# A decoder layer: the tiles of cross-attention and the feed-forward part at other SBUF addresses

## The diff under test

Two empty pieces are put into SBUF, of 24 and of 64 float32 elements in each partition: the first between the row buffers and K/V (`kvT`), the second behind what is held ahead of the tiles of cross-attention and the feed-forward part. No instruction is added or taken out. By remainders by 512 bytes, counted from the start of `acc`:

| tile | before | after |
|---|---|---|
| `acc`, `x1T` (x, high and low), `wq_raw` | 0 | 0 |
| `kvT` (K and V) | 416 | 0 |
| `xwo`, `g`, `u`, `xp`, `xpT`, `xv` | 160 | 0 |
| `wfh`, `wfl` (feed-forward weights) | 0, 320 | 0, 320 |
| the first tiles of the feed-forward part, `x2T` among them | 160 | 0 |

```diff
+LINE_UP = (24, 64)
...
             raw_rows = make_raw_rows(nc, later)
+            sb(later, "rows_end", [P, LINE_UP[0]])
             kvT = sb(later, "kvT", [P, 2 * XKV, B * XL])
             qbias = sb(later, "qbias", [P, B, XPAIRS])
...
-        sb(ctx, "held", [P, HT * D + 2 * KD * FW + RAW_ROWS + 2 * XKV * B * XL + B * XPAIRS])
+        sb(ctx, "held", [P, HT * D + 2 * KD * FW + RAW_ROWS + 2 * XKV * B * XL + B * XPAIRS + sum(LINE_UP)])
```

## What the kernel has to compute

```python
x = layernorm(x + self_attention(x))                       # 4 x 512 x 1024, 32 heads
def cross(query, kv, Wq, bq, Wkv, bkv, Wo, bo):            # 32 heads of 128, 8 K/V heads, 64 context rows
    q = (query @ Wq + bq).reshape(B, L, NKV, G, HDIM)
    k_, v_ = jnp.split(kv @ Wkv + bkv, 2, axis=-1)
    k = k_.reshape(B, Lk, NKV, HDIM)
    v = v_.reshape(B, Lk, NKV, HDIM)
    scores = jnp.einsum('blkgd,bmkd->bkglm', q, k) * scale
    attn = jax.nn.softmax(scores, axis=-1)
    o = jnp.einsum('bkglm,bmkd->blkgd', attn, v).reshape(B, L, NHEAD * HDIM)
    return o @ Wo + bo
x = layernorm(x + cross(x, ctx, ...))
x = layernorm(x + feed_forward(x))                         # base product, gates, 8 experts of rank 16
```

## The kernel as it stood

| | |
|---|---|
| time, median of 3 (lowest, highest) | 2257.2 us (2255.64, 2257.33) |
| the profiled execution's own time, and its span | 2257.31 us, 2255.6 us |
| busy: TensorE, VectorE, ScalarE, GpSimd | 97%, 73%, 49%, 43% of the span |
| mean granted clock of TensorE | 0.992 of full speed |
| matmuls of `L1195` (scores) | 1536 |
| matmuls of `L1225` (probabilities times u) recorded | 1512 |
| matmuls of `L1185` (u) | 384 |

### One profiled run, no edit

One profiled execution on the slowest core, in us unless ns is written; L12 is line 12 of the kernel. 1 busy time (PEld: TensorE's weight loads), 2 busy tenths in 40 slices (PEclk: granted clock), 3 DMA queues, 4 the chain that ended last, 5 costly groups with the idle time before them and its releaser, 6 DMA issues. The chain is left out here.

```text
span 2255.6 us, 39284 instructions
## 1 busy us (share of the span) xinstructions
PE 2198.7 (97%) x12424; PEld 1887.3 (84%) x12424; DVE 1654.7 (73%) x2955; ACT 1094.6 (49%) x2426; POOL 972.6 (43%) x1098
## 2 busy tenths in 40 slices
PE   8999999999999899989999999989999999989997
PEld 7888788888888788988888888878888888879997
DVE  4865499999999644447777777777777777876664
ACT  4211199999999300354444443444444443344342
POOL 4464278888888766212222222212222222232221
PEclk9999989999999999999999999999999999999998
DMA  5444245444444263732122212263122221132111
GB/s 189 150 138 128 94 123 148 119 110 110 109 110 104 96 235 139 261 131 75 57 74 74 74 58 73 75 224 112 57 73 74 74 74 56 61 118 74 74 65 47
DMA packets 132795, 239.06 MB, mean 106 GB/s; under 512 B 49408, under 2 KB 58624, under 8 KB 132736
## 3 DMA queue, kind: packets, MB, share of 16 engines
q1 hardware_dynamic: 126400, 215.22, 30.6%
q10 hardware_dynamic: 6336, 23.07, 2.5%
HBM read 164.82 MB, written 52.43 MB: 96 GB/s over the span
## 5 line engine op out<-in xcount | busy, mean ns | idle before, releaser
L674 POOL TENSOR_TENSOR probs<-probs,share 128x128 f32<-128x128 f32 (+3 forms) x512 | 355.6, 725 | 69.3 <-DVE share L632 69.3
L1391 DVE TENSOR_TENSOR acc<-o_ps,acc 128x512 f32<-128x512 f32 x504 | 334.6, 686 | 67.0 <-PE o_ps L1225 59.5
L1467 POOL TENSOR_TENSOR xp<-xp,xshare 128x512 f32<-128x512 f32 x64 | 66.9, 1046 | 686.4 <-DVE xshare L1380 686.4
L1299 ACT CAST uh<-gu_ps 64x512 fp32r<-64x512 f32 x256 | 148.7, 581 | 296.7 <-PE gu_ps L1185 293.6
L570 ACT ACTIVATE probs<-sc,low 128x128 f32<-128x128 f32 (+3 forms) x512 | 285.6, 605 | 0.0
L1366 DVE TENSOR_TENSOR ul<-gu_ps,uh 64x512 fp32r<-64x512 f32 x256 | 176.2, 688 | 73.0 <-ACT uh L1299 71.2
L636 DVE TENSOR_TENSOR pTl<-tp,pTh 128x512 fp32r<-128x512 f32 (+1 forms) x256 | 208.7, 816 | 7.9 <-ACT pTh L575 2.6
L1195 PE MATMUL s_ps<-x1Th,gh 128*128 128x512 f32 x512 | 206.3, 403 | 2.3 <-DVE x1Tl L1397 2.3
L1225 PE MATMUL o_ps<-uh,xpTh 128*128 128x512 f32 x504 | 206.1, 409 | 2.2 <-DVE acc L1391 2.2
L1195 PE MATMUL s_ps<-x1Tl,gh 128*128 128x512 f32 x512 | 203.2, 397 | 0.0
L1195 PE MATMUL s_ps<-x1Th,gl 128*128 128x512 f32 x512 | 202.4, 395 | 0.0
(11 more groups left out here) (230 smaller groups left out, 5492.4 us busy)
## 6 DMA issues: line engine op xcount, KB each, us to landing
wq_raw<-in_wqT_dram SPq DMA_DIRECT2D x32, 1024.0 KB, 4.9
xwo_raw<-in_xa_wo_dram SPq DMA_DIRECT2D x32, 1024.0 KB, 4.9
qT<-qs SPq DMA_DIRECT2D x384, 64.0 KB, 1.8
x_raw<-in_xT_dram SPq DMA_DIRECT2D x32, 256.0 KB, 3.1
qs<-qk_hi SPq DMA_DIRECT2D x32, 256.0 KB, 2.0
qs<-qk_lo SPq DMA_DIRECT2D x32, 256.0 KB, 2.0
rest<-both SPq DMA_DIRECT2D x64, 128.0 KB, 2.2
attended<-both SPq DMA_DIRECT2D x64, 128.0 KB, 2.3
```

The lines of the kernel that those rows point to most:

```text
L674: nc.gpsimd.tensor_tensor(s, s, share[:, j, q:q + 1].to_broadcast([P, PW[q]]), ALU.mult).then_inc(shared, 1)
L1391: nc.vector.tensor_tensor(a, sum_bank(n, t, j), a, ALU.add).then_inc(added[j], 1)
```

## Timing with the edit

The kernel now needs 0.6% less time.

The changed kernel takes 2243.74 us (median of 5 runs, 2241.81 to 2245.33) against 2257.33 us for the kernel before, measured beside it. The ratio is 0.994, with a 95% interval of 0.9928 to 0.9953. It is 13.6 us faster. The profiled execution has a span of 2242.6 us and a mean granted clock of 0.990 (2255.6 us and 0.992 before), so the clock didn't bring the gain.

What follows compares the result with a forecast made beforehand. The prediction took TensorE to bound cross-attention. It didn't add its terms up: between 7.7 us back from the scores and a slower case near 2265 us it chose nearly nothing, leaning faster: 2256.0 us, range 2248 to 2261 us.

Steps and rivals of the forecast that it cites:

- TensorE is the limit: In cross-attention: TensorE busy 200.00 us of 200, VectorE 156.37, so only the distance between matmuls can move the time.
- the scores alone read x at 0 against g at 160: Cross-attention scores: if this mismatch costs about 5 ns a matmul, the time ends at 2249.5 us.
- the step that made nearly nothing of it: Cross-attention groups also differ in sum length and other engines' work, so likeliest nearly nothing; chance 0.56 within 0.2%.
- the term of the scores: Cross-attention: 1536 score matmuls x 5 ns give back about 7.7 us, 0.34%; chance 0.30 of faster by over 0.2%.
- u and the probabilities already share a remainder and stay as they are: Cross-attention: u, its weights and the probabilities already share 160, so sharing 0 should leave them as they are.
- The way to end slower: In cross-attention, sharing `acc`'s remainder slows 1536 matmuls reading u and probabilities by 5 ns, to about 2265 us; chance 0.14.
- the feed-forward part: Feed-forward part: it gains no common remainder, since its weights' rows don't keep one; counted as zero.

## Looking back

### Why the prediction was wrong

**The cause of the outcome.** TensorE sets the pace of cross-attention, and it streams one tile from SBUF while it loads the next matmul's weights from another. Where those two lay 160 bytes apart by 256 or 512, the 1536 score matmuls followed one another at 234.3 ns; with both at one remainder it is 227.8 ns, and the matmuls of probabilities times u behind them got faster as well. Two runs show that it is the relation of the two: with x, which the scores stream, moved to the remainder of g and the others (and with it the raw query weights behind it in memory), the kernel took 2243.0 us, the whole gain; with g alone, the scores' weights, put back in the changed kernel it took 2257.85 us, the whole loss. Why two reads from such places slow TensorE down is not shown.

**Right: TensorE is the limit, so only the pace of its matmuls can move the time.** TensorE was busy for all of a stretch of 200 us before and after, its waits in cross-attention didn't change (the two largest came to 3.1 and 2.3 us in all, in both), and the sums of distances between its matmuls account for the gain.

**Right as a mechanism: the scores alone read x at 0 against g at 160.** It was read from a gap of 5 ns between neighbouring pieces of one timeline, and put at 7.7 us if real, to end at 2249.5 us. Even taken whole, that is 5.8 us above the measured 2243.74 us.

**Wrong: the step that made nearly nothing of it.** The prediction set against the gap that the groups also differ in the length of their sums (24 against 3) and in what other engines do beside them, and took 2256.0 us with a range down to 2248 us. Neither explained anything. In the changed kernel scores with sums of 24 and the other pieces with sums of three follow at the same 226.7 ns, with the other engines doing the same work. The projections of self-attention, with sums of 24 as well, were 226.8 ns from start to start in the kernel before, where each of their tiles begins at one remainder, against the scores' 234.3; that alone spoke against the length of the sum.

**Wrong: the term of the scores was mis-sized.** 5 ns was the distance to the piece beside, probabilities times u at 230.0 ns, which was itself slowed. The floor is 226.7 ns, at which all pieces settle in the changed kernel. Measured, the scores gained 6.5 ns on average, 9.7 us in the sum, where the prediction had 7.7.

**Wrong: u and the probabilities already share a remainder and stay as they are.** The matmuls that read both went from 230.9 to 228.5 ns, 3.4 us where zero was counted. Matching tiles of their own weren't enough while the scores ahead of them were out of step: with g alone mismatched they were at 231.4 ns. How the pace is carried from one piece to the next was not tested by itself.

**The way to end slower didn't come about.** x sharing its remainder with `acc` costs nothing: with x moved off `acc`'s remainder the kernel was no faster (2243.0 us) than with both at one (2243.74 us).

**Right within 1 us: the feed-forward part.** It lost about 0.5 us where zero was counted.

**Two reads at once.** The Trainium skill, "TensorE: Matmul & The Clock Gate", section "Step-by-step: what each phase is for", says that TensorE has two read ports and that loading the next weights doesn't take read bandwidth from the running matmul; the Trainium skill, "SBUF — State Buffer", section "SBUF: two separate sides", says that TensorE never waits on anyone at SBUF. That the load runs beside the matmul, the traces show (3 ns behind its start). That it costs the matmul nothing doesn't fit the runs: with nothing changed but where the tiles lie, a score takes 227.8 or 234.3 ns, and the measurement decides. That the two reads get in each other's way is the plain reading of it; the traces don't show it directly.

### What to carry to other kernels

In a stretch where matmuls of 512 columns follow without a gap and each has weights of its own, compare start-to-start distances of the groups, not busy shares: here 226.7 ns was the settled pace with tiles in step, and 234.3 ns the mean of the scores without. Look up where in a partition the streamed tile and the weights loaded beside it begin, and make them agree by 256 bytes; 352 bytes of padding in each partition bought 0.6% here. Check every pair in the loop, at the borders of pieces too, since one tile out of step (g) slowed matmuls of other pieces as well and undid the whole gain. The matmuls of g, with 128 columns and float32 operands that aren't split, gained nothing: K/V and the raw query weights lay 416 bytes apart by 512 before (160 by 256) and 0 after, and a matmul took 109.8 and 110.6 ns from start to start.

### What the runs showed of the hardware that wasn't expected

- The cost depends on the difference of the two places and is graded: against x, 0 and 256 bytes gave 227.8 and 228.2 ns for a score, 192 gave 229.8, 128 gave 232.4, 160 gave 234.3 (all with x at 0). Remainder 160 for both gave 227.5 ns. Other differences were not run, and each figure is from one trace.
- The slower pace outlasts its cause: probabilities times u ran at 231.4 ns, with all its own tiles in step, behind scores that weren't. Even in the changed kernel the first matmuls behind g or a transpose run at about 230 to 235 ns before the pace settles at 226.7, where the piece is long enough. The timeline after, behind g:

```profile
1309.33 1.95 PE L1175 MATMUL gu_ps<-kvT,wq_raw 128*128 x16
1311.04 0.48 PE L1228 MATMUL o_ps<-uh,xpTh 128*128 128x512 f32 x1
1311.35 0.40 PE L1228 MATMUL o_ps<-ul,xpTh 128*128 128x512 f32 x1
1311.59 0.40 PE L1228 MATMUL o_ps<-uh,xpTl 128*128 128x512 f32 x1
1311.82 0.40 PE L1228 MATMUL o_ps<-uh,xpTh 128*128 128x512 f32 x1
1312.06 0.39 PE L1228 MATMUL o_ps<-ul,xpTh 128*128 128x512 f32 x1
```

- From 1311.35 the distances are 0.24, 0.23 and 0.24 us, against 0.22 to 0.23 in the settled pieces above. It could be that two streams keep a fixed phase once they have found it; that is a guess, and what inside SBUF or TensorE does it stays open.
- The length of a weight load says nothing of it: 188 ns before and after.
